# Packing the 32-row tail tile of two shared-expert halves into one column-tiled step

## The chip, the core and the metric

The kernel runs on one NeuronCore of a Trainium2 chip. The metric is the device time of one execution in microseconds. A NeuronCore has TensorE (PE: matrix products, which take a stationary operand by a weight load and stream a moving operand through a 128 x 128 array into PSUM), VectorE (DVE), ScalarE (ACT), GpSimd (POOL) and SyncE (SP). ACT, POOL and SP issue DMAs here. Engines run their own programs and wait for each other by semaphores.

## The reference

A gated cross-attention block with quantised query, key and value, and a mixture-of-experts block behind it. The tokens are 8 x 100 = 800 rows of width 512. The change touches the second block alone:

```python
x = x + jnp.tanh(g_xattn[0]) * _L0_xattn_ref(_layernorm(x), ctx_2048, ...)
x = x + jnp.tanh(g_ffn[0]) * _L0_ffn_ref(_layernorm(x), ...)
# in _L0_ffn_ref, xt: (800, 512), E = 16 experts, INTER = 352, top 4 of 16
h = silu(einsum('td,eid->eti', xt, W1)) * einsum('td,eid->eti', xt, W3)
y = einsum('etd,te->td', einsum('eti,edi->etd', h, W2), combine)
z = silu(xt @ Ws1.T) * (xt @ Ws3.T) @ Ws2.T      # shared, inner width 704 = 2 x 352
return y + z
```

## The kernel before

**Tiles.** The 800 tokens are `T` = 7 tiles of 128 rows; the last, the tail, has `TAIL` = 32 real rows. The shared expert of inner width 704 is cut into `SHARED` = 2 parts of 352, each as wide as a routed expert. Weights lie in `arena_a` in slots of `SLOT` columns: slot 0 holds shared part 0 for the whole block, slots 1 to 3 are a ring (`RING`), which begins with shared part 1 and then takes the routed experts. `y_sb` (a view of `v_q`) collects the result of each token tile.

**Steps.** A step is one tile of rows through one part or expert, in fp32. `up` (L789) makes two products of 128 x 352, `w` = 0 and 1, each over `DC` = 4 chunks of the width. ScalarE takes the silu of one (`silu`, L1012), VectorE multiplies by the other (`gate`, L1394), TensorE turns the product (`transpose_hidden`, L800, three transposes), ScalarE copies that out of PSUM (`copy_hidden`, L1018), and `down` (L809) multiplies it with the second weights, 3 chunks by 512 columns. VectorE then adds or copies the result to `y_sb` (`keep_shared`, L1402 and L1405) or to a row buffer (`keep_routed`, L1412). An fp32 matmul of the program stands in the trace as two MATMULs and two weight loads.

**Order on TensorE.** Steps are pipelined by hand by one: in the stretch of step u stand the first half of its `up`, the transposes of step u-1, the second half of its `up`, and the `down` of step u-1. There are three groups of steps:
- the front, `PRE` = 7 steps of shared part 1, one for each token tile. Beside them VectorE ranks the experts and places the tokens, and POOL begins to gather token rows (`load_rows`, L1599);
- 34 routed steps. Their rows are gathered by POOL, turned by a DMA transpose that ScalarE issues (`turn_rows`, L1023), and joined by a ScalarE copy (`join_halves`, L1028). For the first of them ScalarE's program has these behind the `silu` of the last front step;
- the end, `POST` = 7 steps of shared part 0, one for each token tile. Beside them POOL gathers the routed results of each token, 4 for each of 7 tiles, 28 indirect DMAs in all (L1637), in a ring of `NGATHER` = 8 buffers.

**Order on VectorE in the end.** For each of these steps k it runs `gate`, then `keep_shared` of the step before, then `add_gathered` (L1461) until `ADDED[k]` of the 28 are added, then `finish` (L1470: gate and residual) for tiles below k whose four are in. SP stores a tile when it is finished (L562).

Of the kernel before, what the change touches and what calls it, by code (L numbers as in the profile page):

```python
# [7 lines left out]
def gated_xattn_moe_kernel(  # L8
# [27 lines left out]
    T = (NTOK + P - 1) // P  # L36
    TAIL = NTOK - (T - 1) * P
# [15 lines left out]
    MINT = NTOK * TOPK // P  # L53

    SU = SHARED * T
    PRE = T
    POST = SU - PRE

    def shared_step(u):  # L60

        if u < PRE - T:
            return 0, u
        return (1, u - (PRE - T)) if u < PRE else (0, u - T)

    ADDED = [0, 4, 10, 16, 22, 4 * T, 4 * T]
    POS_STEP = 2
    POS, TOT, TOKENS = 0, T * E, (T + 1) * E
    LN_EPS = 1e-5  # L70
# [16 lines left out]
    with ctx:  # L87
# [18 lines left out]
        arena_a = sb("arena_a", [P, DC * KPAD + 3 * DC * D], f32)  # L106
# [12 lines left out]
        ident = sb("ident", [P, P], f32)  # L119
# [70 lines left out]
        half = KPAD // 2  # L190
# [18 lines left out]
        UPC, DNC = 2 * DC * INTER, IC * D  # L209
        SLOT = UPC + DNC  # L210
# [139 lines left out]
        s_h = sem("up_products_done")  # L350
        s_silu = sem("silu_done")
        s_hm = sem("hidden_ready")
# [214 lines left out]
        def _(pe):  # L567
# [218 lines left out]
            def up(src, col, q, w):  # L786

                for k in range(DC):
                    last = mm(ps[:, 1 + 2 * q + w, 0:INTER], src(k),  # L789
                              arena_a[:, bass.ds(col + (w * DC + k) * INTER, INTER)],  # L790
                              start=(k == 0), stop=(k == DC - 1))
                return last

            def transpose_hidden(u, q):

                pe.wait_ge(s_hm, u + 1)
                if not isinstance(u, int) or u >= 1:
                    pe.wait_ge(s_ht, u)
                for c in range(IC):
                    last = nc.tensor.transpose(ps[0:IW[c], 5, c * P:(c + 1) * P],  # L800
                                               h_mul[:, q, c * P:c * P + IW[c]], ident[:, :])
                last.then_inc(s_htr, 1)

            def down(u, col, q):
                pe.wait_ge(s_ht, u + 1)
                if not isinstance(u, int) or u >= 2:
                    pe.wait_ge(s_ya, u - 1)
                for c in range(IC):
                    last = mm(ps[:, 6 + q, :], h_t[0:IW[c], q, c * P:(c + 1) * P],  # L809
                              arena_a[0:IW[c], bass.ds(col + UPC + c * D, D)], start=(c == 0), stop=(c == IC - 1))  # L810
                last.then_inc(s_y, 1)

            def shared(u, number, t, column_of, column_before):

                q = u % 2
                src = lambda k: x2_t[:, k, t * P:(t + 1) * P]
                if u >= 2:
                    pe.wait_ge(s_hm, number - 1)
                up(src, column_of, q, 0)
                if u:  # L820
                    transpose_hidden(number - 1, 1 - q)
                up(src, column_of, q, 1).then_inc(s_h, 1)
                if u == POS_STEP:
                    positions()
                if u == POS_STEP + 2:
                    find_tokens()
                if u:
                    down(number - 1, column_before, 1 - q)

            for u in range(PRE):  # L830
                part, t = shared_step(u)
                if u in (0, PRE - T):
                    pe.wait_ge(s_wready, part + 1)
                shared(u, u, t, part * SLOT, shared_step(max(u - 1, 0))[0] * SLOT)

            def column(s):

                return pe.value_load(weight_col[0:1, bass.ds(s, 1)], min_val=SLOT, max_val=RING * SLOT)
# [5 lines left out]
            def routed(s, q, col, need, col_before, look_up):  # L844

                u = PRE + s
                src = lambda k: xe_t[:, q, k, :]
                pe.wait_ge(s_wready, need)
                pe.wait_ge(s_xec, s + 1)
                pe.wait_ge(s_hm, u - 1)  # L850
                b = (PRE + q) % 2
                up(src, col, b, 0)
                found = look_up()
                transpose_hidden(u - 1, 1 - b)
                up(src, col, b, 1).then_inc(s_h, 1)
                down(u - 1, col_before, 1 - b)
                return found

            def pair(b, first):
                s0, s1 = b * 2, b * 2 + 1  # L860
                before = shared_step(PRE - 1)[0] * SLOT if first else column(s0 - 1)
                c0, need0 = column(s0), needed(s0)
                c1, need1 = routed(s0, 0, c0, need0, before, lambda: (column(s1), needed(s1)))
                routed(s1, 1, c1, need1, c0, lambda: None)
# [7 lines left out]
            last_column = column(pairs * 2 - 1)  # L872
            for k in range(POST):
                shared(PRE + k, pairs * 2 + PRE + k, shared_step(PRE + k)[1], 0, 0 if k else last_column)
            transpose_hidden(pairs * 2 + SU - 1, 1)
            down(pairs * 2 + SU - 1, 0, 1)

        @block.scalar
        def _(act):  # L880
# [128 lines left out]

            def silu(u, q):  # L1010
                act.wait_ge(s_h, u + 1)
                nc.scalar.activation(h_act[:, q, 0:INTER], ps[:, 1 + 2 * q, 0:INTER], ACT.Silu).then_inc(s_silu, 1)  # L1012

            def copy_hidden(u, q):

                act.wait_ge(s_htr, u + 1)
                for c in range(IC):
                    last = nc.scalar.copy(h_t[0:IW[c], q, c * P:(c + 1) * P], ps[0:IW[c], 5, c * P:(c + 1) * P])  # L1018
                last.then_inc(s_ht, 1)
# [36 lines left out]
                silu(pairs * 2 + u, u % 2)  # L1056
            for q in range(2):
                act.wait_ge(s_turn[q], pairs * 16 + 16)
            copy_hidden(pairs * 2 + SU - 1, 1)

        @block.vector
        def _(dve):
# [325 lines left out]
            def gate(u, q):  # L1389

                dve.wait_ge(s_silu, u + 1)
                if not isinstance(u, int) or u >= 2:
                    dve.wait_ge(s_htr, u - 1)
                v.tensor_tensor(h_mul[:, q, 0:INTER], ps[:, 2 + 2 * q, 0:INTER], h_act[:, q, 0:INTER],  # L1394
                                ALU.mult).then_inc(s_hm, 1)

            def keep_shared(u, number):

                part, t = shared_step(u)
                dve.wait_ge(s_y, number + 1)  # L1400
                if u < PRE and (part == 0 or t >= PRE - T):
# [72 lines left out]
            for k in range(POST):  # L1474
                u = PRE + k
                gate(pairs * 2 + u, u % 2)
                if k == 0:
                    keep_routed(pairs * 2 - 1, 1, before_last * 16)
                else:
                    if added:  # L1480
                        dve.wait_ge(s_comb, added)
                    keep_shared(u - 1, pairs * 2 + u - 1)
                if added < ADDED[k]:
                    dve.wait_ge(s_ya, pairs * 2 + u)
                while added < ADDED[k]:
                    add_gathered(added)
                    added += 1
                    if added == (finished + 1) * TOPK and finished < k:
                        finish(finished, pairs * 2 + u)
                        finished += 1  # L1490
                while added >= (finished + 1) * TOPK and finished < k:
# [203 lines left out]
```

## Time and profile before

| what | us |
| --- | --- |
| median of 3 runs (lowest, highest) | 1025.11 (1021.86, 1025.88) |
| the profiled execution | 1019.69 |
| its span | 1017.8 |
| TensorE busy | 964.8 |
| VectorE busy | 635.8 |
| ScalarE busy | 526.5 |
| POOL busy | 457.3 |

The span is what the profiler saw of one execution, from its first to its last instruction; the profiled execution's own time is 1.9 us more. The profile page gives busy times, the chain of work that ended last, and groups of instructions by source line; further views (the chain, the timeline, waits, stretches) can be had for any piece of the span. Matmul durations in the groups and in the timeline include the way through the array, and overlap; the chain counts each only up to the start of the next.

### The profile page before, as it was taken

The numbers are of one execution on the slowest core, as the hardware profiler recorded it, in microseconds if no ns is written. First come the engines' busy times: TensorE is split into PE (matmuls) and PEld (weight loads), VectorE is DVE, ScalarE is ACT, GpSimd is POOL, SyncE is SP. The second block draws the span as 40 slices with busy tenths as digits, with TensorE's granted clock in tenths as the row PEclk, the third lists the DMA queues.
The fourth block names the chain that finished last, engine by engine and source line by source line (L and its number), as shares of the span: only waits on it lengthen the run. The fifth ranks groups of instructions, "written<-read, shape, count | busy, mean of one in ns | idle before, by whom it ended". The sixth has DMA issues, their size and how long they took to land.

```text
span 1017.8 us, 16412 instructions
## 1 busy us (share of the span) xinstructions
PE 964.8 (95%) x5606; PEld 485.2 (48%) x5607; DVE 635.8 (62%) x1130; ACT 526.5 (52%) x1058; POOL 457.3 (45%) x337
## 2 busy tenths in 40 slices
PE   5999999879999999999999989999999999999997
PEld 3444444324434444444444446555555555555553
DVE  5586676589999999999999946861111111111165
ACT  2432222259999999999999952112222222222211
POOL 2053433317887777677767872011222222222173
PEclk9999999979999999999999999999999999999999
DMA  9962443578878878888786556306867877874273
GB/s 317 225 173 112 134 137 121 146 152 143 141 133 136 145 135 135 135 141 144 131 140 125 101 124 257 103 21 156 251 222 223 257 263 224 263 259 119 62 215 108
DMA packets 299200, 166.16 MB, mean 163 GB/s; under 512 B 276352, under 2 KB 276352, under 8 KB 296832
## 3 DMA queue, kind: packets, MB, share of 16 engines
q1 hardware_dynamic: 253472, 130.96, 53.7%
q0 software_dynamic: 7648, 24.91, 7.5%
q10 hardware_dynamic: 38016, 9.44, 5.4%
q8 instruction: 39, 0.64, 0.3%
q14 instruction: 25, 0.20, 0.1%
HBM read 68.67 MB, written 28.90 MB: 96 GB/s over the span
## 4 chain that ended last, share of the span: by engine, by line
PE 57%; POOL 15%; DVE 9%; issue 7%; ACT 6%; DMA 4%; SPq 1%; POOLq 0%; ACTq 0%; DVEq 0%
PE ps L789 21%; POOL arena_a L1576 14%; PE ps L809 12%; PE ps L633 6%; PE ps L616 6%; ACT arena_a L964 5%; PE ps L593 5%; DVE span_max L1207 3%; PE ps L718 2%; DMA q_t<-parts 2%; PE ps L675 2%; PE ps L800 2%; ACT parts L903 1%; DMA wg_sb<-in_wg_t 1%; PE ps L731 1%
## 5 line engine op out<-in xcount | busy, mean ns | idle before, releaser
L1207 DVE TENSOR_REDUCE span_max<-ps 128x1 f32<-128x481 f32 (+2 forms) x400 | 351.3, 904 | 19.5 <-PE ps L633 11.6
L964 ACT ACTIVATE arena_a<-ps,exp_bias,q_step 128x962 uint8<-128x962 f32 (+1 forms) x288 | 329.9, 1157 | 22.8 <-DVE exp_bias L1227 12.7
L1576 POOL CAST arena_a<-arena_a 128x3072 bf16<-128x3072 uint8 x100 | 274.4, 2751 | 120.0 <-DMA arena_a<-arena_a 115.9
L633 PE MATMUL ps<-arena_a,q_t 128*128 128x481 bf16 (+1 forms) x864 | 225.3, 375 | 20.2 <-DVE span_max L1207 8.3
L789 PE MATMUL ps<-arena_a,xt 128*128 x544 | 172.3, 460 | 2.2 <-issue 2.2
L1394 DVE TENSOR_TENSOR proj_d<-ps,proj_f 128x352 f32<-128x352 f32 x48 | 25.1, 524 | 183.6 <-ACT proj_f L1012 183.5
L633 PEld LDWEIGHTS ps<-arena_a,q_t 128*128 128x128 bf16 x864 | 62.7, 98 | 150.2 <-ACT arena_a L964 69.9
L809 PE MATMUL ps<-arena_a,proj_r 128*128 (+3 forms) x288 | 133.6, 600 | 0.8 <-ACT proj_r L1018 0.8
L789 PEld LDWEIGHTS ps<-arena_a,xt 128*128 128x128 f32 x544 | 100.7, 190 | 62.1 <-issue 18.0
L1018 ACT COPY proj_r<-ps 128x128 f32<-128x128 f32 x144 | 28.5, 271 | 195.8 <-PE ps L800 184.5
L1605 POOL DMA_DIRECT2D expert_out<-xt x34 | 19.6, 578 | 160.2 <-DVE xt L1412 160.2
L675 PEld LDWEIGHTS ps<-v_q,arena_a 128*128 128x128 bf16 x2400 | 75.7, 96 | 27.0 <-POOL arena_a L1576 8.0
L616 PE MATMUL ps<-arena_a 128*128 128x512 f32 (+1 forms) x192 | 81.3, 569 | 4.5 <-ACT xt L927 3.6
L593 PE MATMUL ps<-arena_a 128*128 128x512 f32 x184 | 82.5, 593 | 0.6 <-DVE proj_f L1094 0.6
L809 PEld LDWEIGHTS ps<-arena_a,proj_r 128*128 128x128 f32 (+1 forms) x288 | 55.2, 193 | 57.2 <-issue 46.7
L675 PE MATMUL ps<-v_q,arena_a 128*128 128x32 bf16 (+1 forms) x2400 | 78.6, 179 | 2.3 <-POOL arena_a L1576 2.2
L633 PE MATMUL ps<-arena_b,q_t 128*128 128x481 bf16 (+1 forms) x288 | 75.1, 370 | 4.0 <-ACT arena_a L964 0.3
L789 PE MATMUL ps<-arena_a,q_t 128*128 128x352 f32 x224 | 72.2, 468 | 0.0
L1012 ACT ACTIVATE proj_f<-ps 128x352 f32<-128x352 f32 x48 | 22.2, 463 | 85.5 <-PE ps L789 85.5
L616 PEld LDWEIGHTS ps<-arena_a 128*128 128x128 f32 x192 | 36.3, 190 | 47.9 <-issue 39.8
L1412 DVE COPY xt<-ps 128x512 f32<-128x512 f32 x34 | 23.5, 692 | 54.5 <-PE ps L809 54.5
L964 ACT ACTIVATION_READ_ACCUMULATOR arena_a<-ps,exp_bias,q_step 128x1 f32 x288 | 56.1, 195 | 0.0
(179 smaller groups left out, 877.6 us busy)
## 6 DMA issues: line engine op xcount, KB each, us to landing
arena_a<-in_w_up SPq DMA_DIRECT2D x18, 1408.0 KB, 6.5
arena_a<-in_w_down SPq DMA_DIRECT2D x18, 768.0 KB, 9.3
key_parts<-parts SPq DMA_DIRECT2D x23, 512.0 KB, 2.7
expert_out<-xt POOLq DMA_DIRECT2D x34, 256.0 KB, 2.4
arena_a<-in_ctx_t SPq DMA_DIRECT2D x3, 1536.0 KB, 13.4
expert_out<-xt SPq DMA_DIRECT2D x17, 256.0 KB, 2.9
arena_a<-in_wkv SPq DMA_DIRECT2D x2, 1024.0 KB, 12.8
token_rows<-xt SPq DMA_DIRECT2D x7, 256.0 KB, 13.2
```

The costliest lines, as they stand in the source:

```text
L593: last = mm(ps[:, 2 + j % 2, :], src, w_qkv[:, 0 if j < T else 1, k, :], start=(k == 0), stop=(k == DC - 1))
L616: last = mm(ps[:, 4 + v % 2, 0:w], w_qkv[:, 2, k, g * P:(g + 1) * P], ctx_sb[:, k, c * BANK:c * BANK + w], start=(k == 0), stop=(k == DC - 1))
L633: last = mm(ps[:, bank + b, 0:w], q_t[:, head, t * P:(t + 1) * P], k_t[head % NK][:, a:a + w], start=True, stop=True)
L675: last = mm(ps[:, OUT_BANK, 0:w], p_t[n % NPT][:, c, :], v_q[:, c, a:a + w], start=(c == 0), stop=(c == 2 * PC - 1))
L789: last = mm(ps[:, 1 + 2 * q + w, 0:INTER], src(k), arena_a[:, bass.ds(col + (w * DC + k) * INTER, INTER)], start=(k == 0), stop=(k == DC - 1))
L809: last = mm(ps[:, 6 + q, :], h_t[0:IW[c], q, c * P:(c + 1) * P], arena_a[0:IW[c], bass.ds(col + UPC + c * D, D)], start=(c == 0), stop=(c ...
L964: nc.scalar.activation(halves[:, :, a:a + w], ps[:, bank:bank + 2, 0:w], ACT.Exp, bias=exp_bias[:, n % 2:n % 2 + 1], scale=step_of, accum_ ...
L1018: last = nc.scalar.copy(h_t[0:IW[c], q, c * P:(c + 1) * P], ps[0:IW[c], 5, c * P:(c + 1) * P])
L1207: v.tensor_reduce(span_max[:, n % 2, j:j + 1], ps[:, bank:bank + len(blocks), 0:w], AX.XY, ALU.max).then_inc(s_max, 1)
L1394: v.tensor_tensor(h_mul[:, q, 0:INTER], ps[:, 2 + 2 * q, 0:INTER], h_act[:, q, 0:INTER], ALU.mult).then_inc(s_hm, 1)
L1412: v.tensor_copy(y_rows[:, q, :], ps[:, 6 + (PRE + q) % 2, :]).then_inc(s_ya, 1)
L1576: p.tensor_copy(p_t[n % NPT].rearrange("p c q -> p (c q)").rearrange("p (j i) -> p j i", j=2), pt_u8[n % NT8].rearrange("p (i j) -> p j i" ...
```

## The change

The tail tile is taken out of both groups of shared steps. The last front step (u = 6) now computes it for both parts at once, with 32-row products that stand side by side in four groups of 32 columns of the array. In its `up` the four groups are (w, part); in its `down` they are (part, half of the 512 columns), so each fp32 result has a partition quarter of the same PSUM bank. `silu`, `gate` and the transposes of this step work on 64 rows. VectorE sums the two parts of each half with two copies and two additions instead of one copy. The front keeps 7 steps; the end has 6 instead of 7, tiles 0 to 5. With that, `ADDED` loses an entry, and the buffer number of the last step changes from 1 to 0.

```diff
-    SU = SHARED * T
+    SU = SHARED * (T - 1) + 1
     PRE = T
     POST = SU - PRE
+    FRONT = PRE - T
+    CG = TAIL
     def shared_step(u):
-        if u < PRE - T:
-            return 0, u
-        return (1, u - (PRE - T)) if u < PRE else (0, u - T)
-    ADDED = [0, 4, 10, 16, 22, 4 * T, 4 * T]
+        if u == PRE - 1:
+            return None, T - 1
+        if u < PRE:
+            return (0, u) if u < FRONT else (1, u - FRONT)
+        return 0, u - PRE + FRONT
+    ADDED = [0, 4, 10, 16, 22, 4 * T]
...
+            def up_tails(q, ks):
+                for k in ks:
+                    for w in range(2):
+                        for part in range(SHARED):
+                            a = (2 * w + part) * CG
+                            last = mm(ps[a:a + CG, 1 + 2 * q + w, 0:INTER], x2_t[:, k, (T - 1) * P:(T - 1) * P + CG],
+                                      arena_a[:, part * SLOT + (w * DC + k) * INTER:part * SLOT + (w * DC + k + 1) * INTER],
+                                      start=(k == 0), stop=(k == DC - 1))
+                return last
+            def down_tails(u, q):
+                pe.wait_ge(s_ht, u + 1)
+                pe.wait_ge(s_ya, u - 1)
+                for c in range(IC):
+                    for part in range(SHARED):
+                        for half in range(2):
+                            a = (2 * part + half) * CG
+                            w = part * SLOT + UPC + c * D + half * (D // 2)
+                            last = mm(ps[a:a + CG, 6 + q, 0:D // 2], h_t[0:IW[c], q, c * P + part * CG:c * P + (part + 1) * CG],
+                                      arena_a[0:IW[c], w:w + D // 2], start=(c == 0), stop=(c == IC - 1))
+                last.then_inc(s_y, 1)
...
-                up(src, column_of, q, 0)
+                if u == PRE - 1:
+                    up_tails(q, range(0, DC // 2))
+                else:
+                    up(src, column_of, q, 0)
                 if u:
                     transpose_hidden(number - 1, 1 - q)
-                up(src, column_of, q, 1).then_inc(s_h, 1)
+                if u == PRE - 1:
+                    up_tails(q, range(DC // 2, DC)).then_inc(s_h, 1)
+                else:
+                    up(src, column_of, q, 1).then_inc(s_h, 1)
...
+                if part is None:
+                    for half in range(2):
+                        own = y_sb[0:CG, t, half * (D // 2):(half + 1) * (D // 2)]
+                        link(v.tensor_copy(own, ps[half * CG:(half + 1) * CG, 6 + u % 2, 0:D // 2]))
+                        last = v.tensor_tensor(own, ps[(2 + half) * CG:(3 + half) * CG, 6 + u % 2, 0:D // 2], own, ALU.add)
+                    last.then_inc(s_ya, 1)
```

TensorE's program at the last front step, in the kernel before: the `down` of the step before it, its own `up` in two halves around the transposes, and the `down` behind them. L809 is `down`, L789 is `up`, L800 the transposes; the last three rows open the first routed step.

```order
L809 MATMUL ps<-arena_a,proj_r 128x512 x3
L789 MATMUL ps<-arena_a,q_t 128x352 x4
L800 MATMUL ps<-ident,proj_d 128x128 x2
L800 MATMUL ps<-ident,proj_d 96x128
L789 MATMUL ps<-arena_a,q_t 128x352 x4
L809 MATMUL ps<-arena_a,proj_r 128x512 x3
L867 TENSOR_LOAD n_pairs
```

The same place in the changed kernel, where L838 is `down`, L805 the transposes and L815 the matmul of `up_tails`.

```order
L838 MATMUL ps<-arena_a,proj_r 128x512 x3
L815 MATMUL ps<-arena_a,q_t 32x352 x8
L805 MATMUL ps<-ident,proj_d 128x128 x2
L805 MATMUL ps<-ident,proj_d 96x128
L815 MATMUL ps<-arena_a,q_t 32x352 x8
L838 MATMUL ps<-arena_a,proj_r 128x512 x3
L905 TENSOR_LOAD n_pairs
```

Each four matmuls of 128 rows have become eight of 32 rows; what stands ahead and behind is unmoved. One step later, in the first routed step, the three of `down` (128x512) have become twelve of `down_tails` (32x256).

VectorE's program at the end, in the kernel before. L1461 adds a gathered result, L1470 is `finish`, L1394 `gate`, L1405 `keep_shared`.

```order
L1461 SCALAR_TENSOR_TENSOR v_q<-arena_b,weight_j,v_q 32x512 [waits output_combined,outputs_gathered_3]
L1470 SCALAR_TENSOR_TENSOR v_q<-v_q,gates,x_sb 128x512 [waits down_product_read,output_combined]
L1391 REGISTER_ALU
L1394 TENSOR_TENSOR proj_d<-ps,proj_f 128x352 [waits hidden_transposes_done,silu_done]
L1405 TENSOR_TENSOR v_q<-ps,v_q 128x512 [waits down_product_read,down_product_done,output_combined]
L1470 SCALAR_TENSOR_TENSOR v_q<-v_q,gates,x_sb 128x512 [waits down_product_read,output_combined]
L1405 TENSOR_TENSOR v_q<-ps,v_q 128x512 [waits down_product_read,down_product_done,output_combined]
L1470 SCALAR_TENSOR_TENSOR v_q<-v_q,gates,x_sb 32x512 [waits down_product_read,output_combined]
```

The same place in the changed kernel (L1511 adds, L1520 is `finish`, L1455 `keep_shared`).

```order
L1511 SCALAR_TENSOR_TENSOR v_q<-arena_b,weight_j,v_q 32x512 [waits output_combined,outputs_gathered_3]
L1520 SCALAR_TENSOR_TENSOR v_q<-v_q,gates,x_sb 128x512 [waits down_product_read,output_combined]
L1455 TENSOR_TENSOR v_q<-ps,v_q 128x512 [waits down_product_read,down_product_done,output_combined]
L1520 SCALAR_TENSOR_TENSOR v_q<-v_q,gates,x_sb 128x512 [waits down_product_read,output_combined]
L1520 SCALAR_TENSOR_TENSOR v_q<-v_q,gates,x_sb 32x512 [waits down_product_read,output_combined]
```

The `gate` and one `keep_shared` behind the last addition are gone, and both last tiles are finished behind the one `keep_shared` that is left.

## Rows read from the trace of the kernel before

**Rows 1.** The page: span, and busy time of each engine.
```profile
span 1017.8 us, 16412 instructions
PE 964.8 (95%) x5606; PEld 485.2 (48%) x5607; DVE 635.8 (62%) x1130; ACT 526.5 (52%) x1058; POOL 457.3 (45%) x337
```

**Rows 2.** The chain that ended last, a routed step (start us, us, what).
```profile
742.08 2.37 PE ps L789 x8
744.45 2.58 PE ps L809 x6
747.03 2.37 PE ps L789 x8
749.39 0.33 PE ps L800 x3
```

**Rows 3.** The chain, last front step up to the first routed step.
```profile
683.38 2.37 PE ps L789 x8
...
686.08 2.37 PE ps L789 x8
688.45 2.58 PE ps L809 x6
691.03 2.24 issue
```

**Rows 4.** Timeline there: start us, us, engine line op [idle before <-releaser].
```profile
688.49 0.46 ACT L1012 ACTIVATE proj_f<-ps 128x352 f32<-128x352 f32 x1 [1.78 <-PE ps L789]
688.49 1.36 ACTq L1023 DMA_TRANSPOSE xt<-xt  x1
...
691.91 1.16 ACT L1028 COPY xt<-xt 128x1024 uint16<-128x1024 uint16 x1 [2.96 <-DMA xt<-xt]
...
698.99 1.15 ACT L1028 COPY xt<-arena_b 128x1024 uint16<-128x1024 uint16 x1
```

**Rows 5.** Timeline of TensorE in attention: a tail tile (L638), full products (L633).
```profile
302.34 0.58 PE L633 MATMUL ps<-arena_a,q_t 128*128 128x481 bf16 x2
302.85 0.39 PE L638 MATMUL ps<-arena_a,q_t 128*32 128x481 bf16 x4
303.17 0.58 PE L633 MATMUL ps<-arena_a,q_t 128*128 128x482 bf16 x2
...
305.72 0.57 PE L633 MATMUL ps<-arena_b,q_t 128*128 128x482 bf16 x2
306.13 0.57 PE L633 MATMUL ps<-arena_a,q_t 128*128 128x481 bf16 x2
```

**Rows 6.** The chain, narrow fp32 products of the router (128x16).
```profile
629.51 0.80 PE ps L731 x8
```

**Rows 7.** The chain at the end of the kernel.
```profile
1004.32 2.59 PE ps L809 x6
...
1007.08 0.73 DVE v_q L1470
...
1009.61 4.55 PE ps L809 x6
```

**Rows 8.** Timeline of the last 20 us, VectorE and SP.
```profile
1000.17 0.52 DVE L1394 TENSOR_TENSOR proj_d<-ps,proj_f 128x352 f32<-128x352 f32 x1
...
1007.75 0.50 DVE L1394 TENSOR_TENSOR proj_d<-ps,proj_f 128x352 f32<-128x352 f32 x1
1008.18 0.67 DVE L1405 TENSOR_TENSOR v_q<-ps,v_q 128x512 f32<-128x512 f32 x1
...
1008.95 0.75 DVE L1470 SCALAR_TENSOR_TENSOR v_q<-v_q,gates,x_sb 128x512 f32<-128x512 f32 x1
...
1015.81 0.34 SPq L562 DMA_DIRECT2D out<-v_q  x1
```

**Rows 9.** One line, L1637, the gathers: ns min/median/max, first and last start us.
```profile
L1637 POOL DMA_INDIRECT arena_b<-expert_out,slot_i x28: 867/1014/1413, 965.6 to 1004.0; - x28
```

**Rows 10.** DMA issues from 965 us on: size each, median us to landing.
```profile
out<-v_q SPq DMA_DIRECT2D x6, 256.0 KB, 2.9
```

More of the change, by code:

```diff
@@ L798, in transpose_hidden @@
                     pe.wait_ge(s_ht, u)
+                rows = 2 * CG if isinstance(u, int) and u == PRE - 1 else P
                 for c in range(IC):
-                    last = nc.tensor.transpose(ps[0:IW[c], 5, c * P:(c + 1) * P],
-                                               h_mul[:, q, c * P:c * P + IW[c]], ident[:, :])
+                    last = nc.tensor.transpose(ps[0:IW[c], 5, c * P:c * P + rows],
+                                               h_mul[0:rows, q, c * P:c * P + IW[c]], ident[0:rows, 0:rows])
                 last.then_inc(s_htr, 1)
+            def up_tails(q, ks):
[18 more added lines that the diff above has]
+                last.then_inc(s_y, 1)
             def down(u, col, q):
@@ L831, in _ @@
                 part, t = shared_step(u)
-                if u in (0, PRE - T):
+                if u in (0, FRONT):
                     pe.wait_ge(s_wready, part + 1)
-                shared(u, u, t, part * SLOT, shared_step(max(u - 1, 0))[0] * SLOT)
+                shared(u, u, t, None if part is None else part * SLOT, shared_step(max(u - 1, 0))[0] * SLOT)
             def column(s):
@@ L855, in routed @@
                 up(src, col, b, 1).then_inc(s_h, 1)
-                down(u - 1, col_before, 1 - b)
+                if isinstance(s, int) and s == 0:
+                    down_tails(u - 1, 1 - b)
+                else:
+                    down(u - 1, col_before, 1 - b)
                 return found
@@ L860, in pair @@
                 s0, s1 = b * 2, b * 2 + 1
-                before = shared_step(PRE - 1)[0] * SLOT if first else column(s0 - 1)
+                before = None if first else column(s0 - 1)
                 c0, need0 = column(s0), needed(s0)
@@ L874, in _ @@
                 shared(PRE + k, pairs * 2 + PRE + k, shared_step(PRE + k)[1], 0, 0 if k else last_column)
-            transpose_hidden(pairs * 2 + SU - 1, 1)
-            down(pairs * 2 + SU - 1, 0, 1)
+            transpose_hidden(pairs * 2 + SU - 1, (SU - 1) % 2)
+            down(pairs * 2 + SU - 1, 0, (SU - 1) % 2)
         @block.scalar
@@ L1011, in silu @@
                 act.wait_ge(s_h, u + 1)
-                nc.scalar.activation(h_act[:, q, 0:INTER], ps[:, 1 + 2 * q, 0:INTER], ACT.Silu).then_inc(s_silu, 1)
+                rows = 2 * CG if isinstance(u, int) and u == PRE - 1 else P
+                nc.scalar.activation(h_act[0:rows, q, 0:INTER], ps[0:rows, 1 + 2 * q, 0:INTER], ACT.Silu
+                                     ).then_inc(s_silu, 1)
             def copy_hidden(u, q):
@@ L1058, in _ @@
                 act.wait_ge(s_turn[q], pairs * 16 + 16)
-            copy_hidden(pairs * 2 + SU - 1, 1)
+            copy_hidden(pairs * 2 + SU - 1, (SU - 1) % 2)
         @block.vector
@@ L1393, in gate @@
                     dve.wait_ge(s_htr, u - 1)
-                v.tensor_tensor(h_mul[:, q, 0:INTER], ps[:, 2 + 2 * q, 0:INTER], h_act[:, q, 0:INTER],
-                                ALU.mult).then_inc(s_hm, 1)
+                if isinstance(u, int) and u == PRE - 1:
+                    v.tensor_tensor(h_mul[0:2 * CG, q, 0:INTER], ps[2 * CG:4 * CG, 2 + 2 * q, 0:INTER],
+                                    h_act[0:2 * CG, q, 0:INTER], ALU.mult).then_inc(s_hm, 1)
+                else:
+                    v.tensor_tensor(h_mul[:, q, 0:INTER], ps[:, 2 + 2 * q, 0:INTER], h_act[:, q, 0:INTER],
+                                    ALU.mult).then_inc(s_hm, 1)
             def keep_shared(u, number):
@@ L1400, in keep_shared @@
                 dve.wait_ge(s_y, number + 1)
-                if u < PRE and (part == 0 or t >= PRE - T):
+                if part is None:
[4 more added lines that the diff above has]
+                    last.then_inc(s_ya, 1)
+                elif u < PRE and (part == 0 or t >= FRONT):
                     v.tensor_copy(y_sb[:, t, :], ps[:, 6 + u % 2, :]).then_inc(s_ya, 1)
@@ L1487, in _ @@
                     added += 1
-                    if added == (finished + 1) * TOPK and finished < k:
+                    if added == (finished + 1) * TOPK and finished < k + FRONT:
                         finish(finished, pairs * 2 + u)
                         finished += 1
-                while added >= (finished + 1) * TOPK and finished < k:
+                while added >= (finished + 1) * TOPK and finished < k + FRONT:
                     finish(finished, pairs * 2 + u)
```

## The prediction

> **What bounds the kernel now.** The page first: TensorE is busy for 964.8 of 1017.8 us, VectorE and ScalarE are well below [rows 1]. Busy time says nothing about one place, so the chain of waits comes next, for the two places that the change touches. From the first routed step to the last shared one the chain is TensorE alone: two halves of `up` of 2.37 us, transposes of 0.33 and a `down` of 2.58, 7.65 us for a step [rows 2]. The reader is to see that nothing else stands between them. There are two exceptions, and both are where the change works.
>
> At the seam between front and routed steps TensorE stands for 2.24 us behind the last `down` [rows 3]. The timeline tells why [rows 4]: the DMA transpose of the first gathered rows is issued at 688.49, right when the last front `up` ends at 688.45, because ScalarE's program has it behind that step's silu; the copy behind it ends at 693.07, and the first routed step starts at 693.27. So from the end of the last front `up` to the first routed `up` there is a fixed chain of 4.8 us, under which the 2.58 us of `down` disappear.
>
> At the end VectorE is late. The additions of the last gathered rows occupy it until 1007.1, so the gate of the last step starts at 1007.75, although its `up` ended at 1004.32 [rows 7, 8]. TensorE idles, and the last `down` then takes 4.55 us where the others take 2.58 [rows 2, 7]. [...]
>
> **The sum at the end.** One step of 7.65 us leaves TensorE's program. If TensorE were the bound to the very end, that would be the gain, and more, because the late gate goes too. But the gathers don't move. They begin when the last routed rows have landed and are issued by POOL from 965.6 to 1004.0, 28 of them at 1.0 us median plus waits, one in 1.42 us [rows 9]; before and after, the last are added while `ADDED[5]` runs. Their place relative to the routed steps is the same, so VectorE reaches `finish` of tile 4 at 1007.08 in either kernel (times of before, front aside). What stands behind it is now the keep of tile 5, its finish, and the finish of the tail.
>
> Is TensorE done by then? The gate of its last step is now the one at 1000.17 [rows 8]. In the kernel before, gate to `down` was 1007.75 to 1009.61, 1.86 us. So `down` starts at 1002.0 and ends at 1004.6 or, at the lower clock, at 1006.6. Both are ahead of 1007.75, when VectorE is free, so the slower clock there costs nothing; the cover is 1.1 us wide.
>
> Then: keep at 1007.75, finish of tile 5 0.77 later at 1008.52 (spacing 1008.18 to 1008.95), finish of the tail 0.7 later, done at 1010.0. Its store, like before, needs 2.0 us from issue to the end of the span (1015.81 to 1017.8) [rows 8]: 1012.0. The store of tile 5 is larger: issued at 1009.3, a median of 2.9 us to land [rows 10] and some 0.4 behind it give 1012.6. I take 1012.6, the later one. **The end gives 1017.8 - 1012.6 = 5.2 us**, with 4.4 where that store lands 0.8 later behind others, and 5.8 where it is as quick as the small one. I take the middle value since the other 256 KB stores have it.
>
> **The sum in the front.** `up` of the tail is now 16 matmuls of the program, 32 MATMULs in the trace, where there were 16; `down` is 24 where there were 6, of half the columns. One instruction costs 2.37 / 8 = 0.296 us in `up`; one in `down` would cost 2.58 / 6 / 2 = 0.215 us for 256 columns. How many of them share the array in time isn't shown for fp32. The nearest rows are those of attention, in bf16, where neighbours in the program always belong to different column groups: four of them take 302.85 to 303.17, 0.32 us, while two full ones take 305.72 to 306.13, 0.205 each [rows 5]. [...]
>
> In fp32 each matmul is two instructions of the same column group, one behind the other. [...] For 8 matmuls that is 9 x 0.296 = 2.67 us, plus 0.12 for the mode: 2.79 against 2.37, 0.42 more, twice. For `down`, 13 x 0.215 + 0.12 = 2.92 against 2.58, 0.34 more. **The front loses 1.2 us**, or nothing at all if the last half-pair and the mode switch overlap with their neighbours. I take 1.0: the three transposes of that step are half as long (64 rows), some 0.1 us back. The bounds are wide: 3 us gained if all four streams run together, 7.7 lost if none do (both below).
>
> The `up` part counts fully although TensorE idles behind it, since the chain of 4.8 us starts at its end. The `down` part counts too; it sits in the first routed step, where nothing is idle. The other additions are hidden: VectorE has four operations of 32 x 256 for one of 128 x 512, in a stage where it waits for most of each 7.65 us step, and next waits for a later gate; silu and gate have the same 352 columns on fewer rows. Weights aren't touched: shared part 1 leaves its slot when `down` number 7 is done, as before.
>
> [...]
>
> **Together**: 5.2 - 1.0 = 4.2 us. The profiled execution took 1019.69, which gives 1015.5. It lies 5.4 below the median of the three runs, 1025.11, and 2.2 below the fastest. I forecast the median: 1025.1 - 4.2 = **1020.9 us**.
>
> **The rivals.**
> - All four streams run together in fp32 too. Half an `up` is then 4 instruction times, 1.18 + 0.12 = 1.30 instead of 2.37; twice that gains 2.1. `down` is 6 x 0.215 + 0.12 = 1.41, 1.17 less, but the next rows' copy ends at 700.14 [rows 4], 0.8 before the second routed step would start at 693.27 + 7.65, so it counts 0.8. Together 2.9, and the change gains 8.1: **1017.0**. For it: rows 5. Against: there, no two neighbours share a group. The narrow fp32 products at 0.10 us each [rows 6] show that weight loads alone could hold 32 pairs to 3.2 us, so that less of it may come.
> - The fp32 streams don't overlap at all, because weight loads and matmuls of different groups exclude each other. Then `up` takes 32 x 0.296 + 0.24 = 9.7 instead of 4.7, and `down` 24 x 0.215 + 0.12 = 5.3 instead of 2.6: 7.7 lost. This is the case on the other side: **1027.6**, 2.5 slower. It decides once the packed instructions cost over 5.2 us more than the 7.3 that they replace. Against: bf16 overlaps.
> - The granted clock falls at the seam. Idle 2.24 us didn't lower it before; if the packed streams leave the array emptier ahead of it, some 3.4 us of work run at the lower level and cost 1.7 to 3: gain 1 to 2.5, **1023.4**.
> - The end is held by something else and the whole 7.65 or nothing comes: if gathers slip with the shorter program, or stores queue up. Gain 2 to 8.
>
> **How the numbers follow.** Pairs in order 0.52, all together 0.24, no overlap 0.08, clock 0.10, end otherwise 0.06. A measurement of this kernel can tell about 0.5%, 5.1 us, from no change. Of the likeliest case, gains of 3.2 (5.2 - 1.2, less 0.8 at the end) to 5.8 (nothing lost, fast store), a fifth is above 5.1; with nearly all of the second case and a third of the last that makes 0.36 faster. Slower by over 0.5% needs more than any case gives but for mishaps: 0.03. The rest, 0.61, is within 0.5%. The range holds the first two cases and the clock's, with some 1.5 us for medians of runs that spread by 4: 1015.5 to 1025.0.
>
> **What would show it.** In the trace after: the two stretches of `up_tails` at 2.4 to 2.8 us each (1.3: the second case; 4.8: the third), `down_tails` at 2.6 to 2.9; TensorE idle about 2.24 us again at the seam; six steps of 7.65 in the end, the last gate right behind its silu or at most 3.5 us late, TensorE done before the last gathered row is added; the chain of the last 10 us on VectorE, two finishes in a row, and 2 to 3.5 us of store. Wrong would be a lower granted clock around the seam, a keep of tile 5 that waits for TensorE, or gathers that end later than 46 us behind the last routed step's `down`.

## The result, and the profile after

| | median us | runs | ratio to the kernel before (95% interval) |
| --- | --- | --- | --- |
| before | 1022.90 | 9 | |
| changed | 1015.56 (1012.52 to 1019.16) | 9 | 0.9927 (0.9906 to 0.9948) |
| changed, with the later experiments | 1016.37 | 6 | 0.9939 (0.9919 to 0.9960) |

The change makes the kernel 0.6 to 0.7% faster: by the ratios 7.5 us in the first series and 6.2 in the second (the medians differ by 7.3 and, beside a median before of 1021.57 in that series, 5.2). Forecast were 4.2 us and, as the likeliest outcome, a change within 0.5%; the measured one is beyond that. The median of 1015.56 lies just inside the lower end of the range, 1015.5. It is 5.3 us under the 1020.9 forecast, and 2.2 of these are not the change's: the forecast stood on the 1025.11 of three runs before, and nine runs give 1022.90. The profiled execution took 1016.92 us, with a span of 1015.0, within the spread of the runs.

The page of the changed kernel: TensorE has 7.3 us less work than before and its weight loads 7.7 less [rows 1]; the other engines moved by 1 us or less.

```profile
span 1015.0 us, 16420 instructions
PE 957.5 (94%) x5615; PEld 477.5 (47%) x5616; DVE 635.4 (63%) x1131; ACT 525.5 (52%) x1054; POOL 457.5 (45%) x337
```

The chain through the last front step and the first routed step of the changed kernel (start us, us, what). L815 is the matmul of `up_tails`, L829 that of `down_tails`.

```profile
685.52 1.32 PE ps L815 x16
686.84 0.48 PE ps L805 x3
687.32 1.32 PE ps L815 x16
688.64 2.78 PE ps L838 x6
691.41 2.04 issue
693.46 3.96 PE ps L793 x8
697.42 0.51 PE ps L805 x3
697.93 2.62 PE ps L793 x8
700.55 1.44 PE ps L829 x24
701.99 0.32 issue
```

It answers to [rows 3]. Three things are to be seen. The packed stretches take 1.32 us, not 2.8, and `down_tails` 1.44, not 2.9: all four streams run together. The idle time at the seam is still there, 2.04 us, and so is the chain of 4.82 us from the end of the last front `up` (688.64) to the first routed one (693.46). And the first half of the first routed `up` takes 3.96 us, where it takes 2.63 in the kernel before, also behind idle time: in this execution the granted clock fell behind the idle time. The stretch view of the changed kernel shows it in the column behind the engines (0.66 is the mean of the two levels there: 1.00 in 693.46:694.50 and 0.50 in 694.60:697.95; the columns of DMA share and GB/s follow).

```profile
684.00:691.00 7.00, 7.00 (x45) 2.57 (x43) 3.31 (x10) 1.05 (x4) 0.00 (x0) 1.00 0.15 29
693.46:696.90 3.44, 3.44 (x8) 1.87 (x8) 0.00 (x0) 0.00 (x0) 1.84 (x3) 0.66 0.30 83
```

That the streams run together, and not in the order of the program, the records of the single MATMULs tell. The stretch view, of L815 alone (length, busy time and number of MATMULs, then of weight loads), at the start of the first packed stretch:

```profile
685.44:685.50 0.06, 0.05 (x4) 0.05 (x8) 1.00 0.00 0
685.50:685.74 0.24, 0.24 (x4) 0.10 (x8) 1.00 0.00 0
```

Four MATMULs start within 0.02 us of each other, and the next four only 0.30 us later. In the program the second MATMUL of each product stands right behind its first, ahead of the other groups; instructions of one group don't run side by side here (one_group, below, has all 16 in one, and they take 0.303 us each). So the four that start together are one of each group, and the other groups have overtaken the second MATMUL of the first.

The timeline of the end of the changed kernel, VectorE, and TensorE's last transposes and `down` (L1438 gate, L1455 keep, L1511 additions, L1520 finish); it answers to [rows 7, 8].

```profile
1002.50 0.52 DVE L1438 TENSOR_TENSOR proj_d<-ps,proj_f 128x352 f32<-128x352 f32 x1
...
1003.65 3.94 DVE L1511 SCALAR_TENSOR_TENSOR v_q<-arena_b,weight_j,v_q 128x512 f32<-128x512 f32 x5
...
1004.38 4.54 PE L838 MATMUL ps<-arena_a,proj_r 128*128 128x512 f32 x6 [0.76 <-ACT proj_r L1058]
...
1008.24 0.74 DVE L1511 SCALAR_TENSOR_TENSOR v_q<-arena_b,weight_j,v_q 32x512 f32<-32x512 f32 x1 [0.65 <-DMA arena_b<-expert_out,slot_i]
1008.91 0.73 DVE L1520 SCALAR_TENSOR_TENSOR v_q<-v_q,gates,x_sb 128x512 f32<-128x512 f32 x1
1009.57 0.67 DVE L1455 TENSOR_TENSOR v_q<-ps,v_q 128x512 f32<-128x512 f32 x1
1010.35 1.40 DVE L1520 SCALAR_TENSOR_TENSOR v_q<-v_q,gates,x_sb 128x512 f32<-128x512 f32 x2
```

VectorE waits for the last gathered row, then runs finish, keep and two finishes without a pause. TensorE was done at 1008.9, at a granted clock of 0.62 in the mean of that `down` (4.54 us for six instructions, where the one before took 2.74), 0.6 us ahead of the keep at 1009.57.

Since no edit touches the attention stage and yet the seventh front step begins anywhere between 683.4 and 688.6 us in the traces whose front has seven steps (2.1 us later in the changed kernel's than in the trace before), spans can't be compared directly. Two stretches can: from the start of the last front `up` to the start of the second routed step (the seam), and from the first of the 28 gathers to the end of the span (the end). All of the traces:

| kernel | seam, us | clock fell there | end, us | steps in the end |
| --- | --- | --- | --- | --- |
| before | 17.8 | no | 52.2 | 7 |
| changed | 16.8 | yes | 48.0 | 6 |
| changed, again | 15.2 | no | 47.4 | 6 |
| move_alone | (eight front steps) | yes | 45.9 | 6 |
| end_alone, twice | 19.5, 17.8 | yes, no | 46.8, 47.0 | 6 |
| front_alone, twice | 15.2, 16.9 | no, yes | 49.4, 51.9 | 7 |
| one_group | 25.8 | no | 47.0 | 6 |
| group_by_group | 17.9 | yes | 47.8 | 6 |
| one_step_less | 16.8 | yes | 46.9 | 5 |
| rows_turned_early | 12.9 | no | 46.9 | 6 |
| end_reordered | 16.9 | yes | 46.8 | 6 |
| both_edits | 12.9 | no | 46.7 | 6 |

By this table the packed front step is worth 17.8 - 15.2 = 2.6 us, and the end 51.2 - 47.1 = 4.1 (the mean of the three traces with seven end steps, less that of the eight with six and nothing else edited there). The three with seven differ by 2.8 among themselves, so this term is good to about 1.5 us. Taken from the start of the last gather to the end of the span, which leaves out how long the gathers took, the end is 9.5 us in each of those eight traces, and 12.5, 13.9 and 14.1 with seven steps: 4.0. Together some 6.7, where 6.2 and 7.5 were measured. The clock's fall costs 1.7 (16.9 against 15.2 in the two traces of front_alone, 19.5 against 17.8 in those of end_alone), and came with and without the packing.

### The profile page after: what moved, and what is told of

Its sections match the earlier page's. It is cut to its first block, busy times and chain, and to the rows that moved or that the text cites. A ratio compares the mean times of both kernels' runs of the same rounds, so it can differ in the third digit from the quotient of the medians.

```text
span 1015.0 us, 16420 instructions
## 1 busy us (share of the span) xinstructions
PE 957.5 (94%) x5615; PEld 477.5 (47%) x5616; DVE 635.4 (63%) x1131; ACT 525.5 (52%) x1054; POOL 457.5 (45%) x337
## 4 chain that ended last, share of the span: by engine, by line
PE 53%; POOL 19%; DVE 9%; issue 8%; ACT 5%; DMA 4%; SPq 1%; DVEq 0%; POOLq 0%; ACTq 0%
PE ps L793 19%; POOL arena_a L1626 16%; PE ps L838 11%; PE ps L620 6%; PE ps L637 5%; PE ps L597 5%; ACT arena_a L1002 4%; DVE span_max L1247 3%; DMA q_t<-parts 2%; PE ps L722 2%; PE ps L679 2%; PE ps L805 1%; POOL arena_b L1687 1%; DMA arena_b<-expert_out,slot_i 1%; ACT parts L941 1%
## 5 line engine op out<-in xcount | busy, mean ns | idle before, releaser
L1438 DVE TENSOR_TENSOR proj_d<-ps,proj_f 128x352 f32<-128x352 f32 x46 | 24.1, 524 | 182.0 <-ACT proj_f L1051 181.9
L838 PE MATMUL ps<-arena_a,proj_r 128*128 (+3 forms) x276 | 128.2, 601 | 0.8 <-ACT proj_r L1058 0.8
L838 PEld LDWEIGHTS ps<-arena_a,proj_r 128*128 128x128 f32 (+1 forms) x276 | 52.7, 192 | 55.2 <-issue 44.7
L1051 ACT ACTIVATE proj_f<-ps 128x352 f32<-128x352 f32 (+1 forms) x47 | 21.8, 463 | 83.0 <-PE ps L793 82.3
L793 PE MATMUL ps<-arena_a,q_t 128*128 128x352 f32 x192 | 61.9, 467 | 0.0
```

Source lines behind the costliest of these rows:

```text
L793: last = mm(ps[:, 1 + 2 * q + w, 0:INTER], src(k), arena_a[:, bass.ds(col + (w * DC + k) * INTER, INTER)], start=(k == 0), stop=(k == DC - 1))
```

## The experiments

**The theories.** Now held: (a) fp32 streams of four column groups run together, whatever the order of their instructions; (b) the end is paced by gathers and additions, so a whole TensorE step less gives about 4 us; (c) the seam hangs on the issue of the DMA transposes. Rivals: pairs start in program order, so the front gives nothing; TensorE paces the end; the gain is only a 32-column product's being cheap.

**end_alone** leaves the tail's part 0 out of the kernel before; the front isn't touched.

```diff
-    SU = SHARED * T
+    SU = SHARED * T - 1
...
-    ADDED = [0, 4, 10, 16, 22, 4 * T, 4 * T]
+    ADDED = [0, 4, 10, 16, 22, 4 * T]
...
```

> The kernel before with the shared part 0 of the tail tile left out (its rows of the output miss that part): 7 front steps as before, 6 in the end, nothing packed. It measures the end term alone. Theory of the prediction, the end is paced by the gathers: 5.2 us faster than before, or about 4.0 by the two traces (second routed step to the end: 316.7 us before, 312.7 after). Rival, TensorE paces the end: 7.65 us, one whole step, faster.

Measured: 0.9974 (0.9960 to 0.9988), 2.7 us faster; by its trace, an end of 46.8 us, 5.4 shorter than in the trace before and 4.4 shorter than the mean of the three with seven steps. A whole step, 7.65, is excluded. In a second series:

> The same as the earlier run of the end alone (tail's part 0 left out of the kernel before), in other minutes of the chip: 4 us by the traces, 2.7 in the first measurement.

0.9971 (0.9957 to 0.9986), 3.0 us. So the end term is worth less than a step, by any of these measures, and less than the 5.2 forecast.

**front_alone** is the changed kernel with a seventh end step put back, which adds part 0 of the tail a second time.

```diff
-    SU = SHARED * (T - 1) + 1
+    SU = SHARED * T
...
-    ADDED = [0, 4, 10, 16, 22, 4 * T]
+    ADDED = [0, 4, 10, 16, 22, 4 * T, 4 * T]
```

> The changed kernel with a seventh step put back behind the six, which adds part 0 of the tail tile a second time (its output rows count it twice): the packed front step, an end as long as before. It measures the front term alone. Theory now, all four fp32 streams run together: 2.9 us faster than before (2.1 in `up`, 0.8 in `down`), less up to 1.8 where the granted clock falls at the seam. The step as predicted, pairs in order: 1.0 slower. If it and the run without the tail's part 0 add up to the 7.5 of the whole change, the two terms are all there is.

Measured: 0.9986 (0.9968 to 1.0005), 1.4 us faster, and again:

> The same as the earlier run of the packed front with seven end steps: 2.6 us faster than before by the traces (2.0 up to the first routed step, 0.6 in it), 1.4 in the first measurement. If this one and the end alone together reach 6 to 7.5, the two terms are the whole change.

0.9985 (0.9967 to 1.0003), 1.5 us. The traces give 2.6 without the clock's fall. A loss of 1.0 lies outside both intervals; no gain at all does not, so that the front gains is told by its traces and by the whole. But the parts add up to 4.1 and 4.5, the whole to 6.2 and 7.5. Each interval is 1.5 to 2 us to either side, so the gap of some 2.5 us is as wide as its own error; whether the two terms help each other was not settled.

**move_alone** moves the tail's part 0 into an eighth front step of full width, with nothing packed.

```diff
-    PRE = T
+    PRE = T + 1
...
     def shared_step(u):
+        if u < T:
+            return 1, u
+        return (0, T - 1) if u == T else (0, u - T - 1)
...
```

> The kernel before with the tail's part 0 moved from the end to an eighth front step of full width: the move without the packing, same work as before. Theory: the front pays a full step of 7.65, the end gives back 4.0 to 5.2 because gathers pace it, so 2.5 to 3.7 us slower than before. Rival, only TensorE's total counts: no change.

Measured: 1.0038 (1.0021 to 1.0054), 3.9 us slower. The move by itself costs; what pays is that the moved work comes nearly free.

**one_group** writes all packed products to one column group.

```diff
-                            last = mm(ps[a:a + CG, 1 + 2 * q + w, 0:INTER], ...
-                                      start=(k == 0), stop=(k == DC - 1))
+                            last = mm(ps[0:CG, 1 + 2 * q + w, 0:INTER], ...
+                                      start=(k == 0 and part == 0), stop=(k == DC - 1 and part == 1))
...
```

> The changed kernel with all tail products written to one group of 32 columns (they are summed into one place, so the tail rows of the output are wrong): as many instructions, no neighbours in different groups. Theory, the speed comes from four groups at once: `up_tails` 2 x 4.7 instead of 2 x 1.3 us, `down_tails` 5.2 instead of 1.4, 10.5 us slower than the change, so 3 slower than before. Rival, a 32-column product is cheap by itself: as fast as the change, 7.5 faster than before.

Measured: 1.0041 (1.0023 to 1.0059), 4.2 us slower than before, and so 10 to 12 slower than the change (10.5 expected). Its chain at the same place:

```profile
685.42 4.85 PE ps L815 x16
690.27 0.48 PE ps L805 x3
690.75 4.85 PE ps L815 x16
...
705.92 5.30 PE ps L829 x24
```

The same 16 instructions take 4.85 us in one group and 1.32 in four, 0.303 and 0.083 each; the 24 of `down_tails` 5.30 and 1.44. That is 3.7 times, and the front term rests on it: without it the change loses.

**group_by_group** changes nothing but the order of the loops, in `up_tails` as shown and in `down_tails` likewise.

```diff
-                for k in ks:
-                    for w in range(2):
-                        for part in range(SHARED):
+                for w in range(2):
+                    for part in range(SHARED):
+                        for k in ks:
...
```

> The changed kernel with the packed products in another order: all of one column group, then all of the next (4 instructions of a group in a row in each half of `up`, 6 in `down`), where the changed kernel alternates groups after every matmul, two instructions. If matmuls start in program order, a stretch of `up` is 13 instruction times, 3.9 us instead of 1.3, and `down` 21, 4.5 instead of 1.4: 8 us slower than the change. If each group has its own queue, nothing changes: 1.3 and 1.4 us again.

Measured: 0.9950 (0.9928 to 0.9971), beside 0.9939 of the changed kernel in the same series; the intervals overlap almost wholly. Its chain:

```profile
688.59 1.34 PE ps L815 x16
689.93 0.48 PE ps L805 x3
690.41 1.34 PE ps L815 x16
...
703.66 2.80 PE ps L829 x24
```

```profile
703.59:703.70 0.11, 0.11 (x1) 0.11 (x2) 1.00 1.28 291
703.70:703.90 0.20, 0.20 (x2) 0.09 (x2) 1.00 0.47 86
```

> The changed kernel once more, beside the following three and the same runs of the kernel before. The two terms measured apart came to 2.7 and 1.4 us, 4.1 together, where the whole change had come to 7.5. If a term is missing in the parts, this stays at 7.5; if only the spread of the medians is behind it, it comes out between, near the 6.6 of the traces (2.6 in the front, 4.0 in the end).

0.9939 (0.9919 to 0.9960), 6.2 us by the ratio: below the 7.5 of the first series and near the sum of the traces.

**one_step_less** leaves one more step out of the end, tile 5's part 0; the last six additions then follow without a step of their own.

```diff
-    SU = SHARED * (T - 1) + 1
+    SU = SHARED * (T - 1)
...
-    ADDED = [0, 4, 10, 16, 22, 4 * T]
+    ADDED = [0, 4, 10, 16, 22]
...
+            for n in range(added, T * TOPK):
+                add_gathered(n)
             dve.wait_ge(s_comb, T * TOPK)
```

> The changed kernel with another step of the end left out, the shared part 0 of tile 5 (its output misses it). Theory, gathers and additions pace the end of the changed kernel: at most 1 us faster than it. Rival, TensorE still paces it: 7.65 us faster.

Measured: 0.9949 (0.9927 to 0.9971), no faster than the changed kernel at all. In the timeline of its end TensorE's last `down` is over at 995.9, 9 us ahead of VectorE's last addition, which still waits for its gathered row:

```profile
993.00 2.85 PE L838 MATMUL ps<-arena_a,proj_r 128*128 128x512 f32 x6 [0.76 <-ACT proj_r L1058]
...
1005.26 0.74 DVE L1511 SCALAR_TENSOR_TENSOR v_q<-arena_b,weight_j,v_q 32x512 f32<-32x512 f32 x1 [0.40 <-DMA arena_b<-expert_out,slot_i]
1006.03 0.69 DVE L1455 TENSOR_TENSOR v_q<-ps,v_q 128x512 f32<-128x512 f32 x1
```

After the change TensorE no longer paces the end; this is shown, not argued. What holds the 28 gathers can be read from POOL: they took 36.4 to 38.4 us from first to last issue, and in every trace POOL starts each one 0.30 to 0.31 us after the one before it is through, with no longer pause. The first eight, which need no freed buffer, follow each other every 1.34 to 1.37 us on average, the later ones every 1.34 to 1.44. So POOL's issue sets nearly all of the stretch; no edit tested this. The last row lands 2.4 us behind the start of its gather in this run, and VectorE's last addition follows at once.

**rows_turned_early** issues the DMA transposes of the first rows ahead of ScalarE's last front step.

```diff
+                if u == PRE - 1:
+                    for q in range(2):
+                        act.wait_ge(s_xr[q], rows_in(q, q))
+                        turn_rows(q, q)
                 if u:
                     copy_hidden(u - 1, (u - 1) % 2)
                 silu(u, u % 2)
-            for q in range(2):
-                act.wait_ge(s_xr[q], rows_in(q, q))
-                turn_rows(q, q)
```

> The changed kernel with ScalarE issuing the two DMA transposes of the first gathered rows ahead of the last front step's copy and silu instead of behind them. Theory, the idle time at the seam hangs on this issue: the 2.0 us of idle time go, TensorE starts the first routed step right behind `down`, and the granted clock doesn't fall there any more, 2.0 to 3.8 us faster than the change. Rival, the gather or something else holds the seam: no change.

Measured: 0.9903 (0.9881 to 0.9924), 3.7 us faster than the changed kernel of the same series, 0.9939. Its chain, from the second packed stretch on:

```profile
687.76 1.32 PE ps L815 x16
689.08 2.77 PE ps L838 x6
691.86 2.37 PE ps L793 x8
```

No idle time, and the first half of the first routed `up` takes 2.37 us, at a granted clock of 1.00. The intervals of the two runs still touch; the seam in the traces, 12.9 us against 15.2 and 16.8, is the clearer sign. The seam hung on the place of one issue in ScalarE's program.

**end_reordered** and **both_edits** try the end: three additions fewer before the last gate, and the tail's additions last.

```diff
-    ADDED = [0, 4, 10, 16, 22, 4 * T]
+    ADDED = [0, 4, 10, 16, 19, 4 * (T - 1)]
...
-            dve.wait_ge(s_comb, T * TOPK)
+            dve.wait_ge(s_comb, added)
             keep_shared(SU - 1, pairs * 2 + SU - 1)
-            for t in range(finished, T):
+            for t in range(finished, T - 1):
                 finish(t, pairs * 2 + SU)
+            for n in range(added, T * TOPK):
+                add_gathered(n)
+            finish(T - 1, pairs * 2 + SU)
```

> The changed kernel with VectorE's last stretch in another order: three additions fewer ahead of the last gate, then the additions of tile 5, keep and finish of tile 5, and only then the four additions of the tail and its finish, so that the last store is the small one. Theory, behind the last gathered row there are now 6.1 us of finish, keep, two finishes and a large store, and the late gate lets the last `down` run at the lower clock: 3.3 us faster than the change. Rival, earlier keep and finish delay the additions and with them the ring of gathers: no change.

Measured: 0.9939 (0.9920 to 0.9958), the ratio of the changed kernel; 3.3 us more were expected. The last `down` is quick now, 2.85 us in the timeline, and done early; but in the timeline of its end the four additions of the tail have become one block on VectorE, behind everything else:

```profile
1003.15 2.85 PE L838 MATMUL ps<-arena_a,proj_r 128*128 128x512 f32 x6 [0.76 <-ACT proj_r L1058]
...
1007.69 0.69 DVE L1455 TENSOR_TENSOR v_q<-ps,v_q 128x512 f32<-128x512 f32 x1
1008.49 0.75 DVE L1520 SCALAR_TENSOR_TENSOR v_q<-v_q,gates,x_sb 128x512 f32<-128x512 f32 x1
1009.15 3.26 DVE L1511 SCALAR_TENSOR_TENSOR v_q<-arena_b,weight_j,v_q 32x512 f32<-32x512 f32 x4
1012.45 0.74 DVE L1520 SCALAR_TENSOR_TENSOR v_q<-v_q,gates,x_sb 32x512 f32<-32x512 f32 x1
```

No wait stands before them: the rows had landed. What the smaller store and the quick `down` gave, VectorE's own work took back. From the start of the last gather to the end it is 9.8 us here, against 9.5. My price of 3.3 us left out that VectorE, once it doesn't wait, is itself full.

> The changed kernel with both: rows turned early and VectorE's end reordered. If the two places are apart, the gains add up: 3.7 and what the reordered end gives, about 6 to 7 us faster than the change, 13 faster than before.

Measured: 0.9894 (0.9877 to 0.9911), a median of 1010.96 against 1021.91 before, the fastest kernel here, 10.8 us faster by the ratio where 13 were expected. Against 0.9903 of the early turn alone the second edit adds nothing that can be told apart.

## Why the prediction missed

**What bounds the kernel: right.** Both exceptions that it named, the seam and the late VectorE, are what the traces show, and two runs confirm them: rows_turned_early by taking the seam's idle time away, one_step_less by leaving VectorE as late as before although TensorE is done 9 us ahead of it.

**The end: right in kind, too high.** Forecast 5.2 us of a 7.65 us step, measured 4.0 to 4.1 by the traces, 2.7 and 3.0 by the runs. Behind the start of the finish of tile 4 I had 5.5 us (1007.08 to 1012.6); the changed kernel needs 6.1 (1008.91 to 1015.0), nearly all in the two last stores. The rest is the gathers, whose stretch varies by 2 us from trace to trace. The cover of TensorE's last, slow `down` held, with 0.6 us of the 1.1.

**The front: the step that failed.** It was the price of one instruction's time for each matmul of the program, as if the second instruction of a matmul always ran beside the first of the next: 9 x 0.296 us for a half of `up`, 13 x 0.215 for `down`, with a loss of 1.2, taken as 1.0. No run shows this term. In its place the traces show 1.32 us for each packed half of `up` and 1.44 for `down_tails`: the case given as the first rival, priced at 1.30 and 1.41, and a gain of 2.6 (2.9 was forecast for it; the idle 0.32 us ahead of the second routed step are the wait for the row copy named there). TensorE didn't keep the program's order: the first MATMULs of all four groups start within 0.02 us, the second ones 0.30 later. Nor did weight loads hold it up: the 16 pairs of a stretch take 0.083 us each, less than the 0.10 of [rows 6]. That error of 3.6 us is larger than the one at the end, and of the other sign; together they make 6.7 of 4.2. So that the forecast came as near as it did is in part luck.

Two small terms of that sum aren't shown by any run either. The 0.12 us "for the mode" is a difference of two times in [rows 5] (0.32 and 0.205 us), and nothing shows what takes it: a packed half of `up` is 0.14 us longer than 4 x 0.296, and in one_group, where all stand in one group, it is 0.11 longer than 16 x 0.296. And the 0.1 us back for shorter transposes didn't come: the three of that step, 64 rows, take 0.32 us (after_again, in the chain at 696.65), where those of 128 rows take 0.33.

Between the two cases I chose by an assumption that no row shows, that matmuls start in the order of the program whatever their column group. With the instructions of one group one by one (0.303 us each in one_group) that order would make the stretches of group_by_group 3.9 and 4.5 us; they measure 1.34 and 2.80, and the measurement decides: across column groups the order of starts isn't kept here, and the groups hold each other up only in part, where six instructions of one stand in a row. Four streams of fp32 came to 3.7 times the speed of one.

The rows themselves couldn't decide it, but [rows 5] were the nearest, and they showed overlap. I gave more weight to a difference from them (two instructions of one group in a row) than to what they showed.

**The clock** fell at the seam in seven of the twelve traces that have the idle time, changed or not, at 1.7 us each. The prediction named it as a rival, at 1.7 to 3 us, and as a sign of being wrong; the cost is at the lower end of that. The traces show its two levels as 1.00 and 0.50, and the lower one for 3.4 us both in the changed kernel from 694.6 to 698.0, and at the end of the kernel before, from 1010.3 to 1013.7, under the `down` of 4.55 us. But nothing here shows it as the change's doing: it fell in five of the eight traces with a packed step ahead of the idle time and in two of the four without, and end_alone, whose front is that of the kernel before, has it once and once doesn't. What decides it from one execution to the next stays open.

**No overlap** was priced at 9.7 and 5.3 us for the packed products, and 2.5 us slower in all. one_group, which is that case, has 2 x 4.85 and 5.30 in its chain, and is 4.2 slower; the difference is the end, which gave less than 5.2.

## What to carry to other kernels

A product with 32 rows takes a quarter of the columns (the trace lists its weights as 128*32, those of a full one as 128*128); four that don't depend on each other stood side by side here in little more than the time of one: in fp32 0.33 us for four instructions where one takes 0.30, and in bf16 0.32 for four in [rows 5]. Let the groups alternate in the program: four instructions of one group in a row (two fp32 matmuls) cost 0.02 us here (1.34 for 1.32), six cost 1.36 (2.80 for 1.44). Before work is taken from the busiest engine, look for what will be last when it is gone: here one step of 7.65 us was worth about 4, and the next one nothing. Look also at where a DMA is issued in an engine's program: one that stood behind a silu it didn't need cost 2 us of idle time and, in seven of the twelve traces with it, 1.7 us more by the clock.

## What the runs showed of the hardware

- fp32 matmuls of 32 columns in four column groups: 0.083 us each (changed kernel) where one group takes 0.303 (one_group; both 128x352), with the groups alternating or, in group_by_group, four in a row (0.084); with six in a row (128x256) 0.117 there instead of 0.060. With two in a row, the MATMULs of the four groups start within 0.02 us of each other, not in the order of the program.
- Around a packed stretch of the changed kernel the neighbours are slower: the transposes 0.48 instead of 0.33 us, the `down` behind 2.78 instead of 2.58.
- After 2.0 to 2.3 us of idle TensorE time the granted clock fell from 1.00 to 0.50 for 3.4 us in seven of twelve traces, and in one of the two of front_alone and of end_alone each; without the idle time (rows_turned_early, both_edits) it stayed at 1.00 there. The fall cost 1.7 us.
- VectorE needs 0.74 us to add 32x512 and 0.75 for 128x512 (changed kernel): 32 partitions instead of 128 saved nothing.
- POOL issues these indirect gathers one by one, 0.86 to 1.47 us each with 0.30 between them; the four of 32 rows take 0.86 to 1.41, about as long as those of 128.
